# Two attentions' probability transposes as 64-row products in the two row halves of TensorE's array

### Which function is being tuned?

```python
# second layer, self-attention with relative positions, head size 8
score_1 = jnp.einsum('bhqd,bhkd->bhqk', q_head, k_head)
score_2 = jnp.einsum('qmd,qkd->qmk', q_resh, rpk)          # relative keys
attn = jax.nn.softmax((score_1 + score_2) / scaling, axis=-1)
weight_1 = jnp.einsum('bhqk,bhkd->bhqd', attn, v_head)
weight_2 = jnp.einsum('qmk,qkd->qmd', se, rpv)             # relative values, se is attn
...
# second layer's feed-forward block: causal attention, 16 query heads of 64, 4 key heads
scores = jnp.einsum('btghk,bThk->bghtT', qg, k)
scores = jnp.where(mask, scores, -jnp.inf) / np.float32(np.sqrt(K))
p = jax.nn.softmax(scores, axis=-1)
out = jnp.einsum('bghtT,bThv->btghv', p, v).reshape(b, t, HQ * V)
```

### What does the change do?

Each 128 x 128 transpose becomes two products with 64 rows of probabilities each, one in each row half of the array, with a 64 x 64 piece of the identity as the moving operand. The lower rows' results all go to one bank and the upper rows' to the other, and a bank now holds half of the queries of two score blocks. So each copy reads one whole bank and writes runs of 64 elements into the same SBUF layout as before. The waits follow: both banks must be copied before either half starts the next set of transposes, and a copy starts after both blocks of a pair are transposed.

```diff
--- before.py
+++ after.py
@@ -1158,14 +1158,23 @@
                                          rk[64 * z:64 * z + 64, r0:r0 + k1 - k0], start=False, stop=True,
                                          skip_group_check=True).then_inc(SD["sc"], 1)
 
-            def flip(Q, j):
-                k = 4 * Q + j
-                pe.wait_ge(SD["exp"], k + 1)
-                if k >= 2:
-                    pe.wait_ge(SD["pta" if j % 2 == 0 else "ptv"], k // 2)
-                for i in range(NT):
-                    ins = nc.tensor.transpose(ps[:, TB[j % 2], i * P:(i + 1) * P], PB[k % 6][:, i * P:(i + 1) * P], c["ident"])
-                ins.then_inc(SD["t"], 1)
+            def flips(Q, h):
+
+                m = 2 * Q + h
+                if m >= 1:
+                    pe.wait_ge(SD["pta"], m)
+                    pe.wait_ge(SD["ptv"], m)
+                for j in range(2):
+                    k = 2 * m + j
+                    pe.wait_ge(SD["exp"], k + 1)
+                    for i in range(NT):
+                        for z in range(2):
+                            rows = slice(64 * z, 64 * z + 64)
+                            ins = nc.tensor.transpose(ps[:, TB[z], j * 256 + i * 64:j * 256 + i * 64 + 64],
+                                                      PB[k % 6][rows, i * P:(i + 1) * P], c["ident"][rows, rows],
+                                                      tile_position=(64 * z, 0))
+                            if i == NT - 1:
+                                ins.then_inc(SD["t"], 1)
 
             def values(Q):
                 b, w = Q // NW, Q % NW
@@ -1235,14 +1244,12 @@
                 if Q + 1 < NQ:
                     scores(Q + 1)
                 done = Q // NW - 1 if Q % NW == 1 and Q > 1 else None
-                flip(Q, 0)
-                flip(Q, 1)
+                flips(Q, 0)
                 if done is not None:
                     spread_own(done)
                 elif Q >= 1:
                     values(Q - 1)
-                flip(Q, 2)
-                flip(Q, 3)
+                flips(Q, 1)
                 if done is not None:
                     spread_other(done)
                     values(Q - 1)
@@ -1256,18 +1263,19 @@
                 b, u = k // NU, k % NU
                 act.wait_ge(SD["max"], k + 1)
                 if k >= 6:
-                    act.wait_ge(SD["t"], k - 5)
+                    act.wait_ge(SD["t"], 2 * (k - 5))
                 nc.scalar.activation(PB[k % 6], ps[:, k % 5, :], ACT.Exp, bias=nmax[:, u:u + 1],
                                      accum_out=rsum[:, b % 2, u:u + 1]).then_inc(SD["exp"], 1)
 
-            def copy(k):
-                Q, j = k // 4, k % 4
-                act.wait_ge(SD["t"], k + 1)
+            def copy(m):
+                Q, h = m // 2, m % 2
+                act.wait_ge(SD["t"], 4 * m + 4)
                 if Q >= 2:
                     act.wait_ge(SD["pv"], 4 * (Q - 1))
                 if Q == 0:
                     act.wait_ge(SD["spill"], 48 * B)
-                nc.scalar.copy(PT[:, Q % 2, j, :], ps[:, TB[0], :]).then_inc(SD["pta"], 1)
+                nc.scalar.copy(PT[:, Q % 2, 2 * h:2 * h + 2, :].rearrange("p j (t n) -> p j t n", t=NT)[:, :, :, 0:64],
+                               ps[:, TB[0], :].rearrange("p (j t n) -> p j t n", j=2, t=NT)).then_inc(SD["pta"], 1)
 
             def shift(b):
 
@@ -1280,11 +1288,11 @@
                 more = Q + 1 < NQ
                 if more:
                     exp(4 * Q + 4)
-                copy(4 * Q)
+                copy(2 * Q)
                 if more:
                     exp(4 * Q + 5)
                     exp(4 * Q + 6)
-                copy(4 * Q + 2)
+                copy(2 * Q + 1)
                 if more:
                     exp(4 * Q + 7)
                 if Q % NW == 2 and Q > 2:
@@ -1300,12 +1308,13 @@
                 nc.vector.tensor_reduce(nmax[:, k % NU:k % NU + 1], ps[:, k % 5, :], AX.X, ALU.max, negate=True)\
                     .then_inc(SD["max"], 1)
 
-            def copy(k):
-                Q, j = k // 4, k % 4
-                dve.wait_ge(SD["t"], k + 1)
+            def copy(m):
+                Q, h = m // 2, m % 2
+                dve.wait_ge(SD["t"], 4 * m + 4)
                 if Q >= 2:
                     dve.wait_ge(SD["pv"], 4 * (Q - 1))
-                nc.vector.tensor_copy(PT[:, Q % 2, j, :], ps[:, TB[1], :]).then_inc(SD["ptv"], 1)
+                nc.vector.tensor_copy(PT[:, Q % 2, 2 * h:2 * h + 2, :].rearrange("p j (t n) -> p j t n", t=NT)[:, :, :, 64:P],
+                                      ps[:, TB[1], :].rearrange("p (j t n) -> p j t n", j=2, t=NT)).then_inc(SD["ptv"], 1)
 
             def pick(Q):
 
@@ -1361,7 +1370,7 @@
                 if more:
                     top(4 * Q + 4)
                     top(4 * Q + 5)
-                copy(4 * Q + 1)
+                copy(2 * Q)
                 if done is not None:
                     own(done)
                 if more:
@@ -1374,7 +1383,7 @@
                     add(Q - 1)
                 if Q % NW == 0 and Q:
                     invert(Q // NW - 1)
-                copy(4 * Q + 3)
+                copy(2 * Q + 1)
                 if done is not None:
                     other(done)
             invert(B - 1)
@@ -1487,6 +1496,7 @@
                   nmax=cut(8), rsum=cut(8), rinv=cut(8), p0=cut(2 * S), p1=cut(2 * S),
                   **{f"q{i}": cut(S) for i in range(HQ * KD // P)})
         assert used[0] <= ARENA - S
+        PTS = [arena[:, z * 2 * S:(z + 1) * 2 * S] for z in range(2)]
         PTF = [[TF[n + str(h)] for h in range(2)] for n in "tu"]
         yn = arena[:, ARENA - S:ARENA].rearrange("p (i n) -> p i n", i=NT)
         NTQ = HQ * KD // P
@@ -1574,14 +1584,17 @@
 
                 if n == 0:
                     pe.wait_ge(SF["qm"], b * 2 * NTQ + 2 * 6 + 2)
+                if n >= 1:
+                    pe.wait_ge(SF["ptc"], b * 2 * NGF + 2 * n)
                 for h in range(2):
                     pe.wait_ge(SF["nrm"], b * 2 * NGF + 2 * n + h + 1)
-                    if n >= 1:
-                        pe.wait_ge(SF["ptc"], b * 2 * NGF + 2 * (n - 1) + h + 1)
                     for j in range(NT):
-                        ins = nc.tensor.transpose(ps[:, FTB[h], j * P:(j + 1) * P],
-                                                  TF["p%d" % (n % 2)][:, h * S + j * P:h * S + (j + 1) * P], c["ident"])
-                    ins.then_inc(SF["t"], 1)
+                        for z in range(2):
+                            ins = nc.tensor.transpose(ps[:, FTB[z], (NT * h + j) * KD:(NT * h + j + 1) * KD],
+                                                      TF["p%d" % (n % 2)][HALVES[z], h * S + j * P:h * S + (j + 1) * P],
+                                                      c["ident"][HALVES[z], HALVES[z]], tile_position=(KD * z, 0))
+                            if j == NT - 1:
+                                ins.then_inc(SF["t"], 1)
 
             def values(n):
                 pe.wait_ge(SF["ptc"], b * 2 * NGF + 2 * n + 2)
@@ -1635,7 +1648,7 @@
             def exp(n, h):
                 act.wait_ge(SF["max"], b * 2 * NGF + 2 * n + h + 1)
                 if n >= 2:
-                    act.wait_ge(SF["t"], b * 2 * NGF + 2 * (n - 2) + h + 1)
+                    act.wait_ge(SF["t"], b * 4 * NGF + 4 * (n - 2) + 2 * h + 2)
                 for k, (a, i, c0, c1) in enumerate(parts(n)):
                     k8 = n % 2 * 4 + h * 2 + k
                     ins = nc.scalar.activation(TF["p%d" % (n % 2)][:, h * S + c0:h * S + c1], ps[:, FSB[n % 2][h], c0:c1], ACT.Exp,
@@ -1643,12 +1656,13 @@
                 ins.then_inc(SF["exp"], 1)
 
             def copy(n, h):
-                act.wait_ge(SF["t"], b * 2 * NGF + 2 * n + h + 1)
+                act.wait_ge(SF["t"], b * 4 * NGF + 4 * n + 3 + h)
                 if n == 0 and h == 0:
                     act.wait_ge(SF["qr"], b * NTQ + NTQ)
                 if n >= 2:
                     act.wait_ge(SF["pv"], b * 2 * NGF + 2 * (n - 1))
-                nc.scalar.copy(PTF[n % 2][h], ps[:, FTB[h], :]).then_inc(SF["ptc"], 1)
+                nc.scalar.copy(PTS[n % 2].rearrange("p (h j q) -> p h j q", h=2, j=NT)[:, :, :, HALVES[h]],
+                               ps[:, FTB[h], :].rearrange("p (h j q) -> p h j q", h=2, j=NT)).then_inc(SF["ptc"], 1)
 
             def gather(a):
 
```

### What did one profiled run look like?

How to read it: one execution, slowest core, us unless ns; L and a number is a source line. 1 busy time by engine, 2 the same in 40 slices (tenths; PEclk the granted TensorE clock), 3 DMA queues, 4 the chain that set the end, 5 groups by cost and what they waited for, 6 DMA issues and landing times.

```text
span 1573.2 us, 43832 instructions
## 1 busy us (share of the span) xinstructions
PE 1347.7 (86%) x17837; PEld 849.6 (54%) x17837; DVE 999.1 (64%) x2511; ACT 743.4 (47%) x1846; POOL 236.6 (15%) x216
## 2 busy tenths in 40 slices
PE   5888888696489999999994889988998899899755
PEld 3343434294256676676663347634763476357645
DVE  4566675523467777777773677677767775778533
ACT  1323142352066666666661438533853384438433
POOL 2011121124030003030002020003000300030035
PEclk8989899898699999999997999989999999999868
DMA  9700000012340010100003200000000000000031
GB/s 315 270 16 1 16 1 8 12 56 74 116 152 4 10 38 4 26 21 10 10 4 78 50 1 2 3 1 14 1 4 1 14 2 1 1 14 2 1 96 51
DMA packets 56615, 59.07 MB, mean 38 GB/s; under 512 B 27853, under 2 KB 42064, under 8 KB 55264
## 3 DMA queue, kind: packets, MB, share of 16 engines
q1 hardware_dynamic: 53600, 50.97, 10.1%
q0 software_dynamic: 2528, 5.27, 1.0%
q10 hardware_dynamic: 288, 0.03, 0.0%
HBM read 32.56 MB, written 24.14 MB: 36 GB/s over the span
## 4 chain that ended last, share of the span: by engine, by line
PE 73%; DVE 13%; ACT 4%; issue 3%; SPq 3%; DMA 3%; POOL 1%; ACTq 0%; POOLq 0%; DVEq 0%
PE ps L1167 8%; PE ps L1582 5%; PE ps L1596 5%; PE ps L1563 5%; PE ps L265 5%; PE ps L1147 5%; PE ps L1157 4%; PE ps L1188 4%; DVE arena L612 4%; PE ps L1553 3%; PE ps L486 3%; PE ps L1202 2%; PE ps L510 2%; PE ps L1605 2%; PE ps L838 1%
## 5 line engine op out<-in xcount | busy, mean ns | idle before, releaser
L1300 DVE TENSOR_REDUCE nmax<-ps 128x1 f32<-128x512 f32 x256 | 166.6, 683 | 61.5 <-PE ps L1157 60.8
L1641 ACT ACTIVATE arena<-ps,arena 128x512 f32<-128x512 f32 (+3 forms) x256 | 133.6, 532 | 83.5 <-DVE arena L1702 81.5
L1260 ACT ACTIVATE arena<-ps,nmax 128x512 f32<-128x512 f32 x172 | 119.0, 692 | 84.4 <-DVE nmax L1300 83.4
L1702 DVE TENSOR_REDUCE arena<-ps 128x1 f32<-128x512 f32 (+3 forms) x256 | 115.7, 484 | 33.1 <-PE ps L1568 32.7
L1308 DVE COPY arena<-ps 128x512 f32<-128x512 f32 x128 | 87.9, 687 | 35.1 <-PE ps L1167 33.5
L612 DVE TENSOR_REDUCE arena<-ps 128x8 f32<-128x1232 f32 x64 | 88.9, 1436 | 30.1 <-PE ps L474 30.1
L1582 PE MATMUL ps<-sqc,arena 128*128 128x128 f32 x640 | 95.8, 284 | 12.7 <-DVE arena L1712 11.1
L265 PE MATMUL ps<-identb 128*128 128x512 bf16 x366 | 103.9, 447 | 1.4 <-DVE kcol L746 1.4
L1167 PE MATMUL ps<-sqc,arena 128*128 128x128 f32 x688 | 94.2, 280 | 1.8 <-ACT arena L1270 0.9
L1712 DVE TENSOR_SCALAR arena<-arena 128x512 f32<-128x512 f32 (+3 forms) x256 | 92.1, 392 | 5.7
L1651 ACT COPY arena<-ps 128x512 f32<-128x512 f32 x160 | 85.9, 597 | 12.5 <-PE ps L1582 12.5
(11 more groups left out here) (352 smaller groups left out, 2588.5 us busy)
## 6 DMA issues: line engine op xcount, KB each, us to landing
xs_d<-onehot SPq DMA_DIRECT2D x4, 2560.0 KB, 27.8
cw<-in_cw SPq DMA_DIRECT2D x2, 2048.0 KB, 12.0
rv<-in_rv SPq DMA_DIRECT2D x2, 1536.0 KB, 17.6
late<-in_gw SPq DMA_DIRECT2D x3, 1024.0 KB, 10.6
arena<-gs_d SPq DMA_DIRECT2D x23, 129.0 KB, 2.1
onehot<-q_s SPq DMA_DIRECT2D x96, 8.0 KB
arena<-xs_d SPq DMA_DIRECT2D x23, 64.0 KB, 1.8
xs_d<-arena SPq DMA_DIRECT2D x23, 64.0 KB, 1.6
```

The lines of the kernel that those rows point to most:

```text
L1260: nc.scalar.activation(PB[k % 6], ps[:, k % 5, :], ACT.Exp, bias=nmax[:, u:u + 1], accum_out=rsum[:, b % 2, u:u + 1]).then_inc(SD["exp"], 1)
L1300: nc.vector.tensor_reduce(nmax[:, k % NU:k % NU + 1], ps[:, k % 5, :], AX.X, ALU.max, negate=True)\
L1641: ins = nc.scalar.activation(TF["p%d" % (n % 2)][:, h * S + c0:h * S + c1], ps[:, FSB[n % 2][h], c0:c1], ACT.Exp, bias=TF["nmax"][:, k8:k8 ...
L1702: ins = nc.vector.tensor_reduce(TF["nmax"][:, k8:k8 + 1], ps[:, FSB[n % 2][h], c0:c1], AX.X, ALU.max, negate=True)
```

### How fast was the old version?

| what | value |
|---|---|
| time, median of 3 runs | 1577.72 us (1574.89 to 1577.82) |
| the profiled execution's own time | 1574.96 us |
| its span | 1573.2 us |
| TensorE products busy | 1347.7 us (86%), 17837 instructions |
| TensorE weight loads busy | 849.6 us (54%), 17837 instructions |
| VectorE busy | 999.1 us (64%) |
| ScalarE busy | 743.4 us (47%) |
| GpSimd busy | 236.6 us (15%) |
| chain that ended last | PE 73%, DVE 13%, ACT 4% |
| in that chain | L1167 8%, L1582 5% |

### Did it help?

Faster: a run takes 2.6% less time than it did.

| | before | changed |
|---|---|---|
| median | 1576.31 us | 1536.43 us (4 runs, 1527.3 to 1540.7) |
| ratio | | 0.9743, 95% interval 0.9691 to 0.9794 |
| profiled span | 1573.2 us | 1537.8 us |
| PE busy, products | 1347.7 us, 17837 | 1283.5 us, 19493 |
| stage D, first score product to last product | 409.4 us | 392.8 us |

The account below looks back on a forecast made before the run. TensorE was taken to bound both stages. D's 34 us plus F's 10 us, minus 4 us for the later copy, made 40 us less: 1538 us, with a range of 1510 to 1577 us.

Parts of the forecast that it names:

- 34 us for D: Stage D: 33 ns less for each transpose block saves 34 us, nearly all on the path.
- 6 to 7 for F: Stage F: half of 21 us counted, as 10 us, less some 4 us for ScalarE's later first copy.
- The cost of a block: Transposes in D and F: a block falls from 128 ns to an estimated 95 ns, 33 ns less.
- The lower bound: Transposes: at the relative-position products' rate of about 1 ns a column, a block would need 64 ns.
- The upper bound: Transposes: if the halves' loads don't overlap, at most 57 ns per 128 columns, a block needs about 114 ns.
- F's 21 us: Stage F: TensorE's transposes save 21 us, half counted because ScalarE is already busy 56.2 of 66 us.
- The later copy: Starts of F's batches: ScalarE's first copy waits for both blocks, costing some 4 us in all.
- The strongest way to the other side: Halves' loads run in turn, a block needs some 130 ns, waits grow mostly in F: 1588 us; slower had chance 0.09.

### Why was the prediction right, and which of its steps were not?

**Main cause.** A 128 x 128 transpose as two 64-row products costs TensorE 74 ns instead of 128 because the two row halves of the array work at the same time. With the same products all put into the lower half a pair takes 136 ns, and the kernel 0.75% more than before instead of 2.6% less. Inside a set, pairs in two halves start 62 ns apart, and so do single products in one half. The Trainium skill, page "TensorEngine Tiling (Array Packing)", section "Key Properties", says that different tiles can load weights and multiply in parallel; the 62 ns from pair to pair in this trace agree.

**The time.** 1538 us was forecast and 1536.4 measured, but misses cancelled, and that the two agree so closely is luck: TensorE saved more than I said, and less of it reached the end. By stage I had 34 us for D and 6 to 7 for F, and they gave 16.6 and 17.2.

**The cost of a block.** I took 95 ns, the middle with some fixed cost between 64 (halves that overlap fully, from the pace of the relative-position products) and 114 (loads in turn), and so 33 ns less. It is 74 ns in the quickest sets, 54 less; the sets ahead of D's scores took 80 or more. The lower bound was nearly the truth: an existing pair of products with the same part of the array and the same kind of load was the better witness than a worry over loads. The upper bound came from a wrong reading, too: I took 57 ns for a load of 128 columns from value products that load 32 columns each, but four neighbours of these lie in four column groups and start 7 ns apart, so their pace is no measure of one load. In one half alone a load and its product took 62 to 64 ns together. TensorE's saving was up to 89 us, where I had 55.

**D: this step failed.** I counted the saving as nearly all on the path, since VectorE was busy 292 and ScalarE 257 of 410 us. At 54 ns for a block D's 1024 blocks would save 55 us, of which 16.6 reached the end. A busy share of 71% does not say how much room the chain has at the places where it is awaited. In windows over the stage TensorE's busy time fell by 40 us, from 389.5 to 349.6, and its idle time rose from 20 to 44. The runs show where most of the other 38 us went:

- About 10 us in longer waits of the scores for the exponentials. From the last transpose to the next scores it was 12.6 us in all before and 22.3 in the changed kernel. With VectorE's maxima cut to a quarter of their columns it went back to 11.9, and D from 392.8 to 378.9 us, up to 3.4 of these by less time at the lower clock.
- About 9 us in gaps inside sets of products, where no engine is awaited: 8 with 5.2 us idle before, 21 with 14.5 us after. This is one of them in the changed kernel's timeline:

```profile
620.38 0.61 PE L1211 MATMUL ps<-arena,rv 128*32 128x64 f32 x26
621.93 0.54 PE L1211 MATMUL ps<-arena,rv 128*32 128x64 f32 x22 [0.94 <-issue]
```

The 48 products with the relative values are one set with no wait between them, and it breaks after 26. A load of 16 KB of instructions had ended at 620.5 us. All 18 breaks inside D's sets in this trace with over 0.15 us idle, picked without regard to the loads, end 1.2 to 1.5 us behind the end of such a load. That TensorE ran out of instructions is how I read it; the run meant to force it (more instructions in the old kernel) added only 4 loads and left the gaps as they were, so it isn't shown by an intervention.
- At most 7 us by the clock: behind the first 11 us of D, in which it stood at the lower level in both kernels, it did so for 13.7 us after the change and never before.

Some 12 us of the 38 stay without a name.

**F: the right share by a wrong reason, and too small a size.** I halved F's 21 us because ScalarE was busy 85% of the time, and took 4 us more off because its first copy would come later: 6 to 7 us in all. F gave 17.2 of the 34 us that 54 ns for each of its 640 blocks make. Windows over one turn of five units, kernel before and changed (us, busy PE, PEld, DVE, ACT):

```profile
951.19:967.92 16.73, 16.73 (x188) 12.07 (x184) 13.38 (x42) 14.65 (x45) 0.00 (x0) 1.00 0.01 1
```

```profile
943.30:958.57 15.27, 14.51 (x227) 10.66 (x226) 13.27 (x43) 14.50 (x44) 0.00 (x0) 1.00 0.01 3
```

TensorE was busy all of 16.73 us and is now busy 14.51 of 15.27, while ScalarE is at 95%. Yet ScalarE's copies were not the bound: with copies less than half as long the turn took the same 15.27 us, from the first to the second of these lines of its timeline, and TensorE waited for VectorE's scaled probabilities instead:

```profile
925.13 1.01 PE L1593 MATMUL ps<-sqc,arena 64*128 64x64 f32 x16
...
940.40 1.01 PE L1593 MATMUL ps<-sqc,arena 64*128 64x64 f32 x16
```

By these waits the path in this stage went from TensorE to the chain of maximum, exponential and scaling, which no run shortened. The later copy, for which I took off 4 us, cost about 2 in F: with the new waits and the old transposes F's batches took 316.0 instead of 313.8 us, while the kernel as a whole took 0.9965 of its time (0.9933 to 0.9997).

The clock took its part here too. This is the changed kernel near the start of F's first batch; the third number from the right, 0.51, is the granted clock:

```profile
915.00:922.00 7.00, 6.14 (x60) 4.46 (x58) 4.49 (x17) 5.27 (x18) 0.00 (x0) 0.51 0.00 1
```

In three of four batches the clock went down to 1.2 GHz there, after waits of 1.9 and 0.70 us before the first transposes, and these batches took 74.8 us; the fourth, with waits of 1.28 and 0.70 us there and at 2.4 GHz throughout, took 72.2. In the trace before all four stayed at full clock and took 78.0 to 78.6 us. So the drops cost some 8 us. Why they came in the changed kernel and not before was not tried; the kernel before waits at the same place for as long, 1.85 us in its first batch and then 0.53.

**The strongest way to the other side**, loads of the halves in turn and costly waits, did not come: a pair took 74 ns and not 130, and the new waits alone made the kernel no slower. Its 1588 us is what the kernel took with all products in the lower half, where the products start one by one.

### What carries over to other kernels?

Products that use 64 of 128 rows pay when both row halves have some near each other in the queue: here they took 74 ns a pair where one half alone took 136. Each half wrote to a bank of its own; whether it has to was not tried. Price such a pair by an existing pair of the same shape in the trace, and then ask of every stage what stands right behind TensorE: stages in which it was busy 94 to 95% gave back only a third to a half of what its products saved. Find that by following what each set waits for and how close behind the next arrival is, not by the other engines' busy share, and shorten the runner-up in a trial before you count on it.

### What did the runs show of the hardware that I had not expected?

- The order in the queue did not matter within groups of four. With four products of the lower half ahead of four of the upper one, starts still came in pairs 62 ns apart, and the time was the same (1537 us). The Trainium skill, page "TensorE: Matmul & The Clock Gate", section "The mechanism", has the products start strictly in their order and only the weight loads go ahead; strictly in order, four neighbours of one half would have to follow each other as in the kernel that used the lower half alone, 62 to 64 ns apart, and a set of 16 would take nearer to that kernel's 1.09 us than the 0.65 us that it took. The trace shows the order too: of a block's eight products, four of the lower half and then four of the upper one, only the fourth and the eighth report to a semaphore, and in 87 of D's 128 sets these two start next to each other, as seventh and eighth. The measurement decides here.
- TensorE can stall in the middle of a set of products with no engine to wait for, up to 3.6 us at a time, resuming 1.2 to 1.6 us behind the end of a 16 KB load of instructions. The Trainium skill, page "Runtime: NRT & Kernel Launch", section "Instruction fetch mechanics", tells of such 16 KiB blocks and of their cost as mostly hidden; if these stalls are that cost, it was 14.5 us of 393 in this case's D at one load every 4.4 us, and 5.2 us of 409 at one every 5.0.
- Two products of 64 rows and 64 columns in the same half take 136 ns, more than the 128 ns of a full 128 x 128 block, though they stream the same 128 columns. Inside a set it is about 125 ns from one start to the next but one, against 109 from block to block.
